# Attention 1: the transposes of a unit ahead of the scores of the unit two later

## The chip, the cores and the metric

The kernel runs on 8 cores of one Trainium2 chip. Each core runs the same program on its own quarter of the queries of one of the two batch entries; nothing is exchanged. The metric is the device time of the slowest core in microseconds (us): the median of several runs. Before the change it is 697.84 (three runs, 696.48 to 698.46).

## The reference

Four layers, each an attention-like block and a feed-forward block, on x of 2 x 256 x 512 with a context of 2 x 512 x 512. The change concerns the attention of the second layer only:

```python
kv = concat([context, latents])              # 512 + 256 = 768 rows
q = (latents @ Wq)  -> 4 kv heads x 8 groups x 128     # 32 heads
k, v = kv @ Wk, kv @ Wv                      # 4 kv heads
scores = einsum('bqhgd,bkhd->bhgqk', q, k) / sqrt(128)
attn = softmax(scores)
out = einsum('bhgqk,bkhd->bqhgd', attn, v) @ Wo
```

## The kernel before

Every engine walks the same list of steps (`walk`, L661) and does of each step what is its own. An engine is in order: a step's instruction waits for its semaphores, and what stands behind it in the list waits too. So the order of the list, written out by hand in `attention1_steps` (L276), is the order on every engine. `Counts` (L214) holds how often each semaphore will have been raised at a step, and so gives the values to wait for.

Attention 1 has 64 units: 32 heads times two tiles of 128 queries. Eight units (four heads) are a group j = 0 to 7, and r = u % 8 is called the unit's place below. For unit u there are these steps:

- **S(u)**: PE multiplies queries and keys, three products of hi and lo parts for 512 and for 256 columns (L969), into one of two score buffers (u % 2); it waits until the exponential of u-2 has read that buffer. VectorE takes the maximum of each row (nbias, L1518).
- **X(u)**: ScalarE takes the exponential into prob (L1300), once the maximum is there. Its row sum is read by a second instruction.
- **R(u)**: VectorE takes the reciprocal of the sum (L1530), GpSimd multiplies prob by it (L1742).
- **T(u)**: PE transposes prob in six pieces, three into each of two banks (L992, L1003). It waits for GpSimd's result of R(u), and for each bank until it was handed back. ScalarE copies each bank to PT_hi (L1307), VectorE writes the rest PT_lo (L1352), and its end hands the bank back.

In the loop (L301) step u does S(u+2), T(u), perhaps a weight piece, X(u+2), then the filler of its place, perhaps a late weight piece, and R(u+2). The filler of the places is: 0 PV (probabilities times values, for the last four units of the group before); 1 and 2 one Wo (output weights) each; 3 the first q product of the next group; 4 nothing; 5 PV; 6 the second q product and a Wo; 7 a Wo. Results of PV, q and key products go to ScalarE for the hi part (OX_hi, QX_hi, KX_hi) and then to VectorE for the lo part; a Wo is added to X by VectorE (L1548). Group 0 has no PV at place 0 and no Wo at places 1 and 2, but a value product at 0 and a key product at 1. Groups 3 and 5 have key products also at places 2 (512 columns) and 4 (256 columns). The last group has no q, and its loop ends with place 5; T(62), four Wo, T(63) and a PV follow.

A weight piece is 512 columns: ScalarE copies w_hi (L1222), VectorE writes w_lo (L1496). At places 2 and 6 it is late, behind the filler and ahead of R; at the others it is early, between T and X. In group 0 some places have two.

Of the kernel before, what the change touches and what calls it, by code (L numbers as in the profile page):

```python
# [134 lines left out]
def split(load, n=1):  # L135
    return [(k, load, i, n) for i in range(n) for k in ("HI", "LO")]
# [107 lines left out]
def turned(block):  # L244
    return [("xnT", tt) for tt in range(tiles_of(block))]
# [30 lines left out]
def attention1_steps():  # L276


    units = 8 * GROUPS
    per_kv = units // KV_HEADS[2]  # L280

    def brought(load, n):

        parts = split(load, n)
        return [[("W", load), *parts[0:2]], *[parts[i:i + 2] for i in range(2, 2 * n, 2)]]

    def early(r):
        return first[u][1] if u in first else pieces.pop(0) if pieces and r not in (2, 6) else []

    def late(r):  # L290
        return first[u][0] if u in first else pieces.pop(0) if pieces and r in (2, 6) else []

    out = [("begin",), ("V", 0, 0), ("V", 1, 0), *turned(2), ("V", 2, 0), ("K", 0, 1), ("q", 0, 0), ("V", 3, 0), ("W", ("B", "w_o2", 0)),
           ("S", 0), ("S", 1), ("X", 0), ("R", 0), ("X", 1), ("R", 1), ("V", CT, 0), ("q", 0, 1)]
    out_parts = [split(("B", "w_o2", 0), 4)[i:i + 2] for i in range(0, 8, 2)]
    query_parts = brought(("A", "w_q2", 1), 4)
    first = {0: (query_parts[0], []), 1: (query_parts[2], query_parts[1]), 2: (out_parts[0], query_parts[3]),
             3: ([], out_parts[1]), 4: ([], out_parts[2]), 5: ([], out_parts[3])}
    pieces = []
    beside = {0: [("V", CT + 1, 0)], 1: [("K", 1, 1)]}  # L300
    for u in range(units - 2):  # L301
        j, r = divmod(u, 8)
        more = j + 1 < GROUPS
        out += [("S", u + 2), ("T", u), *early(r), ("X", u + 2)]
        if r == 0 and j:
            out += [("PV", 2 * j - 1)]
        if r == 1 and j:
            out += [("Wo", 2)]
        if r == 2 and j:
            out += [("Wo", 3)]  # L310
        if r == 3 and more:
            out += [("q", j + 1, 0)]
        if u % per_kv in (per_kv - 6, per_kv - 4) and per_kv < u < units - per_kv:
            out += [("K", u // per_kv + 1, (u % per_kv - per_kv + 6) // 2)]
        out += beside.get(u, [])
        if r == 5:
            out += [("PV", 2 * j)]
        if r == 6:
            out += [*([("q", j + 1, 1)] if more else []), ("Wo", 0)]
        if r == 7:  # L320
            out += [("Wo", 1)]

        if r == 2 and j:
            pieces = brought(("B", "w_o2", j), 4)
        if r == 6 and j + 2 < GROUPS:
            pieces = brought(("A", "w_q2", j + 2), 4)
        if r == 6 and j + 2 == GROUPS:
            pieces = brought(("A", "w_ex", 0), 4)
        out += [*late(r), ("R", u + 2)]

    return out + [("W", ("B", "w_ex", 1)), ("W", ("A", "w_ex", 2)), ("T", units - 2), ("Wo", 0), ("T", units - 1), ("Wo", 1), ("PV", 2 * GROUPS - 1),
                  ("Wo", 2), ("bn", 3, 0), ("Wo", 3), ("xn", 3, 0), ("bn", 3, 1)]
# [103 lines left out]
def blocks_of_steps(blocks):  # L436
    return [start_steps(), ffn_steps(), attention1_steps(), experts_steps(), attention2_steps(), ffn2_steps(),
            cross_steps(), router_steps()][:blocks]
# [1399 lines left out]
```

## Time and profile before

| what | before |
|---|---|
| median of three runs | 697.84 us |
| profiled execution, its own time | 695.71 us |
| its span, slowest core (1) | 693.9 us |
| spans of the other cores | 680.0 to 690.9 us |
| PE busy | 659.6 us, 95% of the span |
| VectorE (DVE) busy | 447.1 us, 64% |
| ScalarE (ACT) busy | 340.2 us, 49% |
| GpSimd (POOL) busy | 119.0 us, 17% |
| one PT_hi copy (L1307), mean of 160 | 0.490 us |
| one transpose (L1003), mean of 480 | 0.275 us |
| granted clock of PE, every 20 us of 100 to 360 | 1.00 |

The page describes one profiled execution on its slowest core. Attention 1 fills about 96 to 375 us of the span. Matmuls are pipelined, so a record is longer than the distance to the next one: where PE has no gap, the time of a step is read from start to start. Records of VectorE and ScalarE overlap a little in the same way. In a timeline row the brackets say how long the engine was idle before it and what it then waited for.

### The profile page before, as it was taken

How to read it: one execution, taken by the hardware profiler on the slowest of the kernel's cores; microseconds unless marked ns; L12 is line 12 of the kernel's file. 1: busy time of each engine (PE TensorE's matmuls, PEld its weight loads, DVE VectorE, ACT ScalarE, POOL GpSimd, SP SyncE). 2: the span in 40 equal slices, each digit the busy share in tenths (PEclk: the TensorE clock that was granted, in tenths of full speed). 3: DMA queues.
4: the chain of work that ended last, by engine and by line, in shares of the span. 5: the costliest groups of instructions: out<-in, count | busy, mean ns of one | idle time of the engine just before them, and what ended most of it. 6: DMA issues, size and time to landing. Idle time of an engine off the chain costs nothing.

```text
span 693.9 us, 10206 instructions; the slowest of 8 cores (680.0 to 693.9 us)
## 1 busy us (share of the span) xinstructions
PE 659.6 (95%) x3846; PEld 552.8 (80%) x3846; DVE 447.1 (64%) x830; ACT 340.2 (49%) x746; POOL 119.0 (17%) x122
## 2 busy tenths in 40 slices
PE   6899899999999999999999999998998999889996
PEld 2599688888888888898886788886887889758763
DVE  5777738777776777677785768324455438667623
ACT  3556527666655566566573344535557447411101
POOL 1100011222212122122221000001331236500000
PEclk9999999999999999999999999999999999999999
DMA  7567401111111111111103343135232455576910
GB/s 216 165 189 209 178 1 62 61 62 61 61 62 61 62 61 61 62 60 63 61 0 122 122 181 123 60 90 215 70 120 115 182 166 199 154 280 205 298 52 8
DMA packets 15632, 79.49 MB, mean 115 GB/s; under 512 B 2336, under 2 KB 2592, under 8 KB 8544
## 3 DMA queue, kind: packets, MB, share of 16 engines
q1 hardware_dynamic: 15584, 78.84, 34.2%
q8 instruction: 31, 0.51, 0.3%
q14 instruction: 17, 0.14, 0.1%
HBM read 78.70 MB, written 0.13 MB: 114 GB/s over the span
## 4 chain that ended last, share of the span: by engine, by line
PE 69%; DVE 12%; DMA 8%; issue 5%; ACT 3%; POOL 2%; SPq 0%; POOLq 0%; ACTq 0%; DVEq 0%
PE banks L752 16%; PE banks L754 15%; PE banks L753 15%; PE banks L1003 6%; PE banks L770 5%; PE banks L959 3%; PE banks L774 2%; DMA scale<-in_scale_w 2%; DMA raw_C<-in_w_k 2%; DMA pk<-in_packed_w 1%; DVE w_A_lo L1496 1%; PE banks L1034 1%; DVE PT_lo L1352 1%; DVE w_B_lo L1496 1%; DMA raw_B<-in_w_v 1%
## 5 line engine op out<-in xcount | busy, mean ns | idle before, releaser
L1742 POOL TENSOR_SCALAR prob<-prob,rinv 128x768 f32<-128x768 f32 x80 | 72.5, 909 | 346.2 <-DVE rinv L1530 346.2
L1307 ACT ACTIVATE PT_hi<-banks 128x384 fp32r<-128x384 f32 x160 | 70.0, 490 | 55.8 <-PE banks L1003 55.5
L1352 DVE TENSOR_TENSOR PT_lo<-banks,PT_hi 128x384 fp32r<-128x384 f32 x160 | 80.9, 546 | 0.7 <-ACT PT_hi L1307 0.7
L1003 PE MATMUL banks<-ident,prob 128*128 128x128 f32 x480 | 66.9, 275 | 5.7 <-DVE PT_lo L1352 4.9
L1003 PEld LDWEIGHTS banks<-ident,prob 128*128 128x128 f32 x480 | 54.0, 140 | 10.2 <-issue 6.1
L1300 ACT ACTIVATE prob<-banks,nbias 128x768 f32<-128x768 f32 x64 | 58.0, 907 | 4.0 <-DVE nbias L1518 3.3
L1518 DVE TENSOR_REDUCE nbias<-banks 128x1 f32<-128x768 f32 x64 | 59.9, 938 | 0.0
L752 PE MATMUL banks<-KX_hi,QX_hi 128*128 128x512 f32 (+1 forms) x160 | 56.0, 350 | 0.0
L753 PE MATMUL banks<-KX_lo,QX_hi 128*128 128x512 f32 (+1 forms) x160 | 54.3, 339 | 0.0
L754 PE MATMUL banks<-KX_hi,QX_lo 128*128 128x512 f32 (+1 forms) x160 | 54.3, 339 | 0.0
L752 PE MATMUL banks<-PT_hi,VX_hi 128*128 128x512 f32 (+1 forms) x144 | 53.2, 369 | 0.0
L754 PE MATMUL banks<-PT_hi,VX_lo 128*128 128x512 f32 (+1 forms) x144 | 51.2, 355 | 0.0
L753 PE MATMUL banks<-PT_lo,VX_hi 128*128 128x512 f32 (+1 forms) x144 | 51.1, 355 | 0.0
L1222 ACT ACTIVATE w_B_hi<-raw_B 128x512 fp32r<-128x512 f32 (+2 forms) x58 | 47.6, 837 | 3.8 <-PE banks L754 3.5
L752 PE MATMUL banks<-H_hi,w_A_hi 128*128 128x256 f32 x168 | 48.5, 289 | 0.8 <-DVE w_A_lo L1496 0.7
L754 PE MATMUL banks<-H_hi,w_A_lo 128*128 128x256 f32 x168 | 47.2, 281 | 0.0
L753 PE MATMUL banks<-H_lo,w_A_hi 128*128 128x256 f32 x168 | 47.1, 281 | 0.0
L1723 POOL TENSOR_TENSOR rstd<-var,neg_half 128x1 f32<-128x1 f32 x13 | 8.3, 637 | 208.9 <-DVE var L1387 208.9
L1222 ACT ACTIVATE w_A_hi<-raw_A 128x512 fp32r<-128x512 f32 (+2 forms) x47 | 36.4, 784 | 15.1 <-PE banks L774 7.5
L1496 DVE TENSOR_TENSOR w_A_lo<-raw_A,w_A_hi 128x512 fp32r<-128x512 f32 (+2 forms) x46 | 39.7, 870 | 6.0 <-ACT w_A_hi L1222 6.0
L1496 DVE TENSOR_TENSOR w_B_lo<-raw_B,w_B_hi 128x512 fp32r<-128x512 f32 (+2 forms) x46 | 39.7, 869 | 4.7 <-ACT w_B_hi L1222 4.7
L1352 DVE TENSOR_TENSOR OX_lo<-banks,OX_hi 128x512 fp32r<-128x512 f32 x16 | 11.1, 691 | 42.7 <-ACT OX_hi L1312 42.7
(292 smaller groups left out, 1602.4 us busy)
## 6 DMA issues: line engine op xcount, KB each, us to landing
raw_B<-in_w_o SPq DMA_DIRECT2D x15, 1024.0 KB, 5.0
raw_A<-in_w_q SPq DMA_DIRECT2D x12, 1024.0 KB, 5.0
scale<-in_scale_w SPq DMA_DIRECT2D x6, 1024.0 KB, 13.0
raw_A<-in_w_ex SPq DMA_DIRECT2D x4, 1024.0 KB, 6.1
raw_B<-in_w_ex SPq DMA_DIRECT2D x4, 1024.0 KB, 6.1
raw_C<-in_w_k SPq DMA_DIRECT2D x3, 1024.0 KB, 10.6
raw_A<-in_w_gu SPq DMA_DIRECT2D x6, 512.0 KB, 3.5
raw_Q<-in_w_q SPq DMA_DIRECT2D x3, 1024.0 KB, 7.6
```

The lines of the kernel that those rows point to most:

```text
L752: nc.tensor.matmul(o, a[0], b[0], start=start, stop=False)
L753: nc.tensor.matmul(o, a[0], b[1], start=False, stop=False)
L754: return nc.tensor.matmul(o, a[1], b[0], start=False, stop=stop)
L770: nc.tensor.matmul(o, a[p], b[q], start=i + j == 0, stop=False)
L1003: m = nc.tensor.transpose(t[:, m_ * P:m_ * P + P], probs(block, u)[:, kk:kk + P], ident[:, :])
L1222: copy(w[slot][0][:, at:end], raw[slot][:, at:end], ACT.Copy).then_inc(sem("hi_" + slot), 1)
L1300: copy(probs(block, u)[:, :], S[u % 2], ACT.Exp, bias=nbias[:, u % 4:u % 4 + 1], scale=scale, accum_out=rsum[:, u % 4:u % 4 + 1]).then_inc ...
L1307: copy(turned_probs(block, u, 0, half), src, ACT.Copy).then_inc(sem("hi"), 1)
L1352: tt_(dst, src, f32(hi_), ALU.subtract).then_inc(sem(done), 1)
L1496: tt_(w[slot][1][:, at:end], raw[slot][:, at:end], f32(w[slot][0][:, at:end]), ALU.subtract)\
L1518: nc.vector.reduce_max(nbias[:, u % 4:u % 4 + 1], S[u % 2], AX.X, negate=True).then_inc(sem("bias"), 1)
L1742: nc.gpsimd.tensor_scalar(p[:, :], p[:, :], rinv[:, u % 4:u % 4 + 1], 1.0, ALU.mult, ALU.mult)\
```

## The change

In the loop of attention 1 the two steps S(u+2) and T(u) change places, so on every engine T(u) comes first.

```diff
     for u in range(units - 2):
         j, r = divmod(u, 8)
         more = j + 1 < GROUPS
-        out += [("S", u + 2), ("T", u), *early(r), ("X", u + 2)]
+        out += [("T", u), ("S", u + 2), *early(r), ("X", u + 2)]
         if r == 0 and j:
             out += [("PV", 2 * j - 1)]
```

The loop runs for u = 0 to 61. PE and VectorE have work in both steps; ScalarE has work in T only, GpSimd and SP in neither. No wait changes its value: what S waits for is counted in X and in q and key products, and what T waits for in R and T.

## Rows read from the trace of the kernel before

**Rows 1.** Waits, 90 to 370 us: engine, line waited for: us, times, longest.
```profile
PE banks L1003 <- DVE PT_lo L1352: 1.6, 3, 1.1
...
ACT prob L1300 <- DVE nbias L1518: 3.3, 3, 2.5
```

**Rows 2.** Timeline of PE, group 4, places 3 to 5: start, us, engine, line, what.
```profile
254.53 0.36 PE L752 MATMUL banks<-H_hi,w_A_hi 128*128 128x256 f32 x1
...
257.47 0.39 PE L752 MATMUL banks<-KX_hi,QX_hi 128*128 128x512 f32 x1
...
258.52 0.82 PE L1003 MATMUL banks<-ident,prob 128*128 128x128 f32 x6
259.09 0.48 PE L752 MATMUL banks<-KX_hi,QX_hi 128*128 128x512 f32 x1
...
260.52 0.92 PE L1003 MATMUL banks<-ident,prob 128*128 128x128 f32 x6
261.20 0.49 PE L752 MATMUL banks<-PT_hi,VX_hi 128*128 128x512 f32 x1
```

**Rows 3.** Timeline of ScalarE, VectorE and GpSimd, same stretch.
```profile
257.67 0.60 ACT L1286 ACTIVATE QX_hi<-banks 128x512 fp32r<-128x512 f32 x1 [0.91 <-PE banks L754]
...
258.30 0.69 DVE L1501 SCALAR_TENSOR_TENSOR QX_lo<-banks,QX_hi 128x512 fp32r<-128x512 f32 x1 [1.36 <-ACT QX_hi L1286]
258.91 0.15 DVE L1530 RECIPROCAL rinv<-rsum 128x1 f32<-128x1 f32 x1
258.98 0.94 DVE L1518 TENSOR_REDUCE nbias<-banks 128x1 f32<-128x768 f32 x1
259.83 1.01 DVE L1352 TENSOR_TENSOR PT_lo<-banks,PT_hi 128x384 fp32r<-128x384 f32 x2
...
259.15 0.91 POOL L1742 TENSOR_SCALAR prob<-prob,rinv 128x768 f32<-128x768 f32 x1 [3.59 <-DVE rinv L1530]
```

**Rows 4.** Timeline, group 0 and its start: pairs of ScalarE and VectorE.
```profile
99.49 0.90 ACT L1300 ACTIVATE prob<-banks,nbias 128x768 f32<-128x768 f32 x1 [2.49 <-DVE nbias L1518]
...
100.52 0.16 DVE L1530 RECIPROCAL rinv<-rsum 128x1 f32<-128x1 f32 x1 [1.06 <-ACT prob L1300]
...
113.89 0.94 DVE L1518 TENSOR_REDUCE nbias<-banks 128x1 f32<-128x768 f32 x1
...
114.87 0.90 ACT L1300 ACTIVATE prob<-banks,nbias 128x768 f32<-128x768 f32 x1 [0.41 <-DVE nbias L1518]
...
115.76 0.62 ACT L1222 ACTIVATE w_B_hi<-raw_B 128x512 fp32r<-128x512 f32 x1
...
116.41 0.69 DVE L1496 TENSOR_TENSOR w_B_lo<-raw_B,w_B_hi 128x512 fp32r<-128x512 f32 x1
```

**Rows 5.** Timeline, group 4, place 2: a Wo and its sum.
```profile
251.43 0.47 PE L770 MATMUL banks<-w_B_hi,OX_hi 128*128 128x512 f32 x1
...
253.11 0.69 DVE L1548 TENSOR_TENSOR X<-banks,X 128x512 f32<-128x512 f32 x1
```

**Rows 6.** Timeline, the last T of the stage behind GpSimd.
```profile
369.61 0.91 POOL L1742 TENSOR_SCALAR prob<-prob,rinv 128x768 f32<-128x768 f32 x1 [4.58 <-DVE rinv L1530]
...
370.57 0.88 PE L1003 MATMUL banks<-ident,prob 128*128 128x128 f32 x6
```

**Rows 7.** Timeline, group 7: end of its first PV, start of its second.
```profile
351.27 0.39 PE L752 MATMUL banks<-KX_hi,QX_hi 128*128 128x512 f32 x1
...
351.47 0.60 ACT L1312 ACTIVATE OX_hi<-banks 128x512 fp32r<-128x512 f32 x1 [2.20 <-PE banks L754]
...
352.10 0.69 DVE L1352 TENSOR_TENSOR OX_lo<-banks,OX_hi 128x512 fp32r<-128x512 f32 x1 [2.71 <-ACT OX_hi L1312]
...
363.71 0.48 PE L752 MATMUL banks<-PT_hi,VX_hi 128*128 128x512 f32 x1
```

**Rows 8.** PE in attention 2: a wait, and the window behind it (engines' busy, PEclk, DMA).
```profile
475.90 0.48 PE L752 MATMUL banks<-w_C_hi,H_hi 128*128 128x512 f32 x1 [2.89 <-DVE qvar L1510]
...
476.00:480.00 4.00, 4.00 (x12) 3.15 (x13) 2.30 (x6) 2.42 (x6) 1.45 (x2) 0.62 0.71 250
```

## The prediction

> **What bounds the kernel now.** I read the page first (it is in the table above), then the waits of PE in the stage of attention 1, then the timeline engine by engine over places 3 to 5 of one group of eight units. PE is the bound: in this stage it waits for VectorE's PT_lo three times, 1.6 us in all, the longest 1.1 us [rows 1]. That is nearly all that a better order could win here. The timeline shows a regular step. q runs from 254.53 to 257.47 (2.94). S starts at 257.47, T at 258.52, the next S at 259.09; S and T together cost 1.62, or 1.69 with the 0.07 to 0.08 that the first matmul after a T takes longer (0.48 for 0.39) [rows 2]. What the reader is to see is how little runs between a late link and the PE that needs it. In group 4, place 3 is q and place 4 has nothing but S and T. The q result is copied by ScalarE at 257.67 and by VectorE at 258.30, the reciprocal comes at 258.91, GpSimd scales the probabilities from 259.15 to 260.06 [rows 3]. The T of place 5 needs them. It starts at 260.52, though the S ahead of it ends at 260.22 (259.09 and 1.05 and 0.08): there it waited not for GpSimd but for the bank, which PT_lo, begun at 259.83 behind the maximum of 258.98, hands back [rows 2, 3].
>
> **The change part by part.** Nothing is added or removed: 62 times S(u+2) and T(u) change places, on PE and on VectorE; ScalarE, GpSimd and SP keep their order, as they do nothing for S, and no DMA is moved past a queue. Three edges move.
>
> (1) On PE, T(u+2) loses one S of cover. Between the end of what place r multiplies and T(u+2) there stood S, T, next filler, S; now it is T, S, next filler. This S is 1.05 long (257.47 to 258.52) [rows 2].
>
> (2) On VectorE the maximum of S(u+2) comes behind both PT_lo(u). As the exponential waits for the maximum and ScalarE is in order, PT_hi(u+1) queues behind exp(u+2). Before, maximum, PT_hi and PT_lo overlapped; now they form a ring. Its links: PT_hi to its PT_lo 0.53 (the copy 0.49 on the page, and a signal); second PT_lo 0.47 later, the maximum 0.46 after that (a pair holds VectorE 0.93: its record of 1.01 less an overlap of 0.08, as the 0.94 of a maximum is followed after 0.85); maximum to exponential 0.98 (113.89 to 114.87); exponential to ScalarE's next work 0.89 (114.87 to 115.76) [rows 3, 4]. Sum 3.33 a step, against 3.10 for PE in a place with one Wo: 1.69 plus its 1.41, for the Wo starts at 251.43 and its result reaches VectorE 1.68 later [rows 5].
>
> (3) The bank of T comes free earlier, by up to the 0.85 of the maximum. This is the gain: the 1.6 us, and some 0.28 at place 5 of five groups [rows 1, 2].
>
> The other links, each once. Weight piece on ScalarE to the one on VectorE 0.65 (115.76 to 116.41); less the same overlaps, 0.1 and 0.08, it holds ScalarE 0.52 and VectorE 0.61. Exponential to reciprocal 1.03 (99.49 to 100.52) [rows 4]. Result of q visible 3.14 after its start, to VectorE 0.63, to the reciprocal 0.61, to GpSimd 0.24, GpSimd 0.91 [rows 2, 3]; GpSimd's end to PE 0.05 (369.61 + 0.91 to 370.57) [rows 6].
>
> Now the walk for a plain group, zero at the end of its first PV, where both engines have had time to catch up; place r has T(8 + r) and S(10 + r). The copies of PV come at 0.20 and 0.83 (351.27 to 351.47 and 352.10) [rows 7], the reciprocal at 1.44. Place 1: PT_hi from 0.70, PT_lo 1.51 to 2.44, maximum 2.44, exp(11) 3.42; VectorE goes on with a weight piece (3.29 to 3.89), the Wo sum (to 4.57), the reciprocal; GpSimd is done at 5.73. PE: T 0, S, Wo; next T at 3.10. Place 2: PT_hi only at 4.30 (behind exp), PT_lo 4.82 to 5.75, maximum 5.75, exp(12) 6.73, Wo sum to 7.28, late weight piece on ScalarE at 7.61 and VectorE 8.26 to 8.86, reciprocal, GpSimd done 10.02. PE's next T at 6.20 needs 5.78: passes. Place 3: PT_hi 8.13, PT_lo 8.93 (behind the reciprocal) to 9.86, maximum 9.86, exp(13) 10.84. PE: S to 7.89, q to 10.83. The q result is there at 11.03, but ScalarE is in exp(13) until 11.72: copy, 12.35, reciprocal 12.96, GpSimd 13.21 to 14.12, signal 14.17. Place 4: PE's T at 10.83 (needs 10.07) and S end at 12.52. **Place 5's T stands from 12.52 to 14.17: 1.65.** PV starts 1.69 later, at 15.86. Before, PV began 3.73 after q's end (257.47 to 261.20) [rows 2], here 14.56. Net +1.30.
>
> Places 5 to 0: q (2.94) and the two PV (18 matmuls of 512 columns, 4.4 at the rate of q's 24 of 256) are long cover, and the T behind Wo1 of place 7 finds its probabilities 0.3 early. I put nothing there, either way. Who has this spot: groups 1, 2, 4 and 6, so 4 x 1.30 = 5.2. Groups 3 and 5 carry key products at places 2 and 4; at q's rate the one at 4 (12 of 256) lasts 1.5 and the one at 2 (12 of 512) 2.9. The second lets the ring catch up ahead of place 3, the first stands ahead of T of place 5, which then passes by 0.3: 0. Group 7 has no q: T of place 4 needs 10.07 and is reached at 7.89 (2.18 lost), T of place 5 needs exp(13) 10.84 + 1.03 + 0.24 + 0.91 + 0.05 = 13.07, reached at 11.76 (1.3 lost); PV starts at 14.76 against 12.44 before (351.27 to 363.71) [rows 7]: +2.3. Group 0 has the T of place 3 without any filler ahead of it. It waits already, the 1.1 of [rows 1]; taking group 7's 2.18, that is +1.1; its place 5 is a plain one, +1.3; places 1 and 2 carry two weight pieces each, VectorE 0.61 more, of which I count 0.5. Together +2.9.
>
> Sum: 5.2 + 2.3 + 2.9 = **+10.4 us**. The gain of (3) is inside, as I compared with starts that contain these waits. The stage behind is covered: its next weights are asked for some 3 us later, by VectorE's lag, but are split only after the two last T, the last PV and four Wo. The profiled execution took 695.7 (span 693.9 and 1.8 around it), so 706.1; it lies 2.1 under the median 697.84 of the runs, and the forecast is set against that median: **708.2**. Its own range is 705 to 712.
>
> **A rule weighed against a row.** In attention 2 PE waits 2.89 us for qvar. Over the 4 us behind that wait the granted clock is 0.62 [rows 8], so for about three quarters of them PE ran at the lower level, 1.2 instead of 2.4 GHz, and 4 x 0.38 = 1.5 us were lost. The wait of 1.1 [rows 1] is followed by nothing of the kind: the clock is 1.00 throughout the stage (table above). My waits of 1.3 to 2.2 lie between the two; five of the eight are nearer the 1.1, and I take the clock as kept. The Trainium skill, "TensorE: Matmul & The Clock Gate", section "HAM oscillation — how this bites in real kernels", says that waits repeated in a loop can put the clock down afresh in every pass. The row of the 2.89 wait agrees; no row here shows it for shorter ones. By the rule the time is that of the first rival.
>
> **The rivals.** *The clock falls too.* For: the 2.89 row. Against: the row of 1.1. If it falls after each of seven waits the price is 7 x 1.5 = 10.5, hence 718.7; after the three longest, 4.5, hence 712.7. Chance 0.13.
>
> *No ring.* If the maximum is not much delayed, the q copy starts at 11.03, and place 5's T can go at 13.47 instead of 14.17. Then a plain group costs 0.6 (2.4 for four) and groups 0 and 7 perhaps half of 5.2: +5.0, 702.8. For it: VectorE is idle for 1.4 to 2.7 before its q and PV copies, which lets it recover [rows 3, 7]; against it: places 1 and 2 give it only 3.1 each for work of 3.1. Chance 0.15.
>
> *Faster.* Were the early bank what counts, the 1.6, five times 0.3 and a little at group 7 would go: -3.3, 694.5. It decides if GpSimd's probabilities are there within 1.69 of q's end; the rows give 2.6 (257.47 to 260.06) [rows 3]. I see no way, and give it 0.04.
>
> *No effect within 0.3%.* The freed bank gives back what the late T loses, wait for wait: 697.8. Against: the two sizes, 3.3 and 10.4, would have to meet. Chance 0.06.
>
> **How the numbers follow.** Forecast 0.62, clock 0.13, no ring 0.15, faster 0.04, no effect 0.06. 0.3% (2.1 us) is about what a measurement of this kernel can tell from no change. Slower by more: 0.62 + 0.13 + 0.15 = 0.90; same 0.06; faster 0.04. The range takes in the forecast, most of the no-ring case and the first step of the clock case: 702 to 714.
>
> **What would show it.** Right: in the waits of PE, the T line (L1003) now waits for GpSimd's prob, some eight times, 1.3 to 2.2 each, at place 5 of groups 0, 1, 2, 4, 6 and places 4 and 5 of group 7, and none at place 5 of groups 3 and 5; ScalarE's exp waits for nbias in nearly every step, where it now waits three times [rows 1]. Step (2) is wrong if ScalarE's q copy at place 3 starts 0.2 behind PE's last matmul, as before. The prediction is wrong if the T line waits as little as before, or if PEclk falls below 1.00 in the stage.

## The result and the profile after

The changed kernel takes 711.31 us (median of four runs, 708.15 to 713.42) against 697.9: ratio 1.019, 95% interval 1.0153 to 1.0228. A second measurement of the same order (below) gave 1.0167 (1.013 to 1.0204). It is slower, as forecast, since both intervals lie above 1; whether by as much as 2% they leave open. The 711.3 us lie in the range of 702 to 714 and 3.1 above the forecast of 708.2. The profiled execution took 709.5, its slowest core 707.7.

I compare stages, because the whole time scatters by several us between runs. The stage of attention 1 is read from the first S to the first transpose of the next stage:

| | eight cores, us |
|---|---|
| before | 286.3 to 286.5 |
| after | 297.0 to 297.7 |
| forecast | 286.4 + 10.4 = 296.8 |

The waits of PE and ScalarE in the stage, columns as in [rows 1]:

```profile
PE banks L1003 <- POOL prob L1742: 12.9, 8, 2.5
...
ACT prob L1300 <- DVE nbias L1518: 86.7, 63, 2.5
```

And on the page of after, the busy times and the transposes (busy, mean ns, idle before and its releaser):

```profile
PE 667.0 (94%) x3845; PEld 557.8 (79%) x3846; DVE 450.2 (64%) x830; ACT 338.1 (48%) x746; POOL 119.0 (17%) x122
...
L1003 PE MATMUL banks<-ident,prob 128*128 128x128 f32 x480 | 67.6, 278 | 16.4 <-POOL prob L1742 12.9
```

Against [rows 1] the three waits of T for PT_lo (1.6 us) are gone, and eight waits for GpSimd's prob (12.9 us) have come; they are 12.9 of the 16.4 us that the page has as idle before the transposes. ScalarE's exponential waited three times for the maximum; now it does 63 times of 64. The waits for prob are the loss (the sum is at the end, under the total), those for the maximum the ring.

A plain group, number 1, places 1 to 5, in the timeline of after; first PE, then ScalarE, VectorE and GpSimd. They answer to [rows 2, 3]:

```profile
144.49 0.81 PE L1003 MATMUL banks<-ident,prob 128*128 128x128 f32 x6
...
152.41 0.28 PE L752 MATMUL banks<-H_hi,w_A_hi 128*128 128x256 f32 x1
...
155.26 0.82 PE L1003 MATMUL banks<-ident,prob 128*128 128x128 f32 x6
155.83 0.48 PE L752 MATMUL banks<-KX_hi,QX_hi 128*128 128x512 f32 x1
...
158.69 0.87 PE L1003 MATMUL banks<-ident,prob 128*128 128x128 f32 x6 [1.55 <-POOL prob L1742]
...
160.47 0.40 PE L752 MATMUL banks<-PT_hi,VX_hi 128*128 128x512 f32 x1
...
151.23 0.90 ACT L1300 ACTIVATE prob<-banks,nbias 128x768 f32<-128x768 f32 x1 [1.57 <-DVE nbias L1518]
...
155.36 0.90 ACT L1300 ACTIVATE prob<-banks,nbias 128x768 f32<-128x768 f32 x1 [1.34 <-DVE nbias L1518]
...
156.25 0.59 ACT L1286 ACTIVATE QX_hi<-banks 128x512 fp32r<-128x512 f32 x1
...
153.46 1.00 DVE L1352 TENSOR_TENSOR PT_lo<-banks,PT_hi 128x384 fp32r<-128x384 f32 x2
154.38 0.95 DVE L1518 TENSOR_REDUCE nbias<-banks 128x1 f32<-128x768 f32 x1
...
156.87 0.69 DVE L1501 SCALAR_TENSOR_TENSOR QX_lo<-banks,QX_hi 128x512 fp32r<-128x512 f32 x1 [0.95 <-ACT QX_hi L1286]
157.48 0.15 DVE L1530 RECIPROCAL rinv<-rsum 128x1 f32<-128x1 f32 x1
...
157.73 0.90 POOL L1742 TENSOR_SCALAR prob<-prob,rinv 128x768 f32<-128x768 f32 x1 [3.18 <-DVE rinv L1530]
```

Zero is the T of place 1, at 144.49. PT_lo of place 3 begins at 8.97, the maximum behind it at 9.89, exp(13) at 10.87, the q copy at 11.76 (it follows exp with no gap, though q's result is there at 11.06, its start at 7.92 and 3.14 more), GpSimd at 13.24, T of place 5 at 14.20, PV at 15.98. Read from the bottom up, each row begins where the one that it waits for has ended.

### The profile page after: what moved, and what is told of

Its sections match the earlier page's. It is cut to its first block, busy times and chain, and to the rows that moved or that the text cites. A ratio compares the mean times of both kernels' runs of the same rounds, so it can differ in the third digit from the quotient of the medians.

```text
span 707.7 us, 10205 instructions; the slowest of 8 cores (694.4 to 707.7 us)
## 1 busy us (share of the span) xinstructions
PE 667.0 (94%) x3845; PEld 557.8 (79%) x3846; DVE 450.2 (64%) x830; ACT 338.1 (48%) x746; POOL 119.0 (17%) x122
## 4 chain that ended last, share of the span: by engine, by line
PE 61%; DVE 17%; issue 7%; ACT 6%; DMA 6%; POOL 2%; SPq 0%; ACTq 0%; POOLq 0%; DVEq 0%
PE banks L752 14%; PE banks L754 14%; PE banks L753 14%; PE banks L1003 5%; PE banks L770 4%; PE banks L959 3%; DVE PT_lo L1352 2%; DMA scale<-in_scale_w 2%; DVE nbias L1518 2%; PE banks L774 2%; ACT prob L1300 2%; DMA raw_C<-in_w_k 1%; DVE w_B_lo L1496 1%; DVE w_A_lo L1496 1%; ACT w_B_hi L1222 1%
## 5 line engine op out<-in xcount | busy, mean ns | idle before, releaser
L1003 PE MATMUL banks<-ident,prob 128*128 128x128 f32 x480 | 67.6, 278 | 16.4 <-POOL prob L1742 12.9
L1003 PEld LDWEIGHTS banks<-ident,prob 128*128 128x128 f32 x480 | 56.5, 142 | 26.4 <-POOL prob L1742 15.4
L752 PE MATMUL banks<-KX_hi,QX_hi 128*128 128x512 f32 (+1 forms) x160 | 61.0, 381 | 0.0
L1222 ACT ACTIVATE w_A_hi<-raw_A 128x512 fp32r<-128x512 f32 (+2 forms) x47 | 36.6, 786 | 13.4 <-PE banks L774 7.5
## 6 DMA issues: line engine op xcount, KB each, us to landing
raw_C<-in_w_k SPq DMA_DIRECT2D x3, 1024.0 KB, 10.5
```

The source lines that it names most:

```text
L752: nc.tensor.matmul(o, a[0], b[0], start=start, stop=False)
L1003: m = nc.tensor.transpose(t[:, m_ * P:m_ * P + P], probs(block, u)[:, kk:kk + P], ident[:, :])
L1222: copy(w[slot][0][:, at:end], raw[slot][:, at:end], ACT.Copy).then_inc(sem("hi_" + slot), 1)
```

## The experiments

All of them use one helper, so that an engine can have an order of its own. `first(engine, u)` is the line that differs; r is the place, j the group. Line numbers of these kernels are a few higher (T is L1009, R on GpSimd L1748, the S products L758).

```diff
-        out += [("S", u + 2), ("T", u), *early(r), ("X", u + 2)]
+        pair = [("T", u), ("S", u + 2)] if first(engine, u) else [("S", u + 2), ("T", u)]
+        out += [*pair, *early(r), ("X", u + 2)]
```

My theory has two parts: PE reaches T of place 5 one S (1.05) sooner, and the maximum behind PT_lo makes a ring that delays the probabilities. The rivals are that one of the two does it alone, that every place loses a little, or that PE's clock is the cause.

### The new order on VectorE alone

```diff
+    return engine == "dve"
```

> T ahead of S in the order of VectorE alone; PE keeps S ahead of T. The stage of attention 1, from the first S to the first transpose of the next stage, is 286.4 us before and 297.3 to 297.7 with the whole change. Theory (lost cover and ring, both): PE has its S of cover back, but the maximum still stands behind PT_lo, so ScalarE's exp waits for nbias in nearly every step. Worked as in the prediction: T of place 5 in a plain group waits 1.2 instead of 1.55, the group costs 0.9 more than before; group 7 about 1.9, group 0 about 2. Stage about 294, total about +7.5. Rival A (only PE's lost cover counts): stage 284 to 286.4, no wait of T left. Rival B (only VectorE's order counts): stage 297.5, as with the whole change.

Stage 294.2 to 296.1, where about 294 was expected; the core on which PE's clock stayed at 1.00 (6) has 294.2. Ratio 1.0116 (1.0054 to 1.0178). The waits, and T of place 5 in group 1:

```profile
PE banks L1009 <- POOL prob L1748: 5.8, 6, 1.2
PE banks L758 <- ACT prob L1306: 1.9, 3, 1.0
...
ACT prob L1306 <- DVE nbias L1524: 78.9, 63, 2.5
...
159.47 0.88 PE L1009 MATMUL banks<-ident,prob 128*128 128x128 f32 x6 [0.91 <-POOL prob L1748]
```

Rival A falls: PE's order is that of before, and 8 to 10 us are lost all the same (7.8 where the clock was kept). The ring alone does it: 63 waits for the maximum, and T at place 5 waits 0.91. Rival B falls too, as 1 to 3 us of the loss are missing (2.8 where the clock was kept in both, 294.2 against 297.0).

### The new order on PE alone

```diff
+    return engine == "pe"
```

> T ahead of S in the order of PE alone; VectorE takes the maximum first, as before. Theory: the maximum now waits for an S that ends later, and both PT_lo stand behind it, so the bank comes back late: T waits 0.3 to 0.4 for PT_lo at places with one Wo (7, 1, 2), and about 1.8 at place 5. A plain group costs about 2.5, the two with key products about 1, group 0 about 3, group 7 about 3.5: stage about 304, total about +18, and the waits of T are for PT_lo. Rival (the order on VectorE is what makes the loss, PE's lost cover alone is 1.05 in a few places): stage 286.4 plus 0.6 for each of five groups and some 2 for the last, about 291.

Stage 306.8 to 307.0, ratio 1.0273 (1.0246 to 1.0301): 20.5 us, the worst of all, and 3 above what I had worked out. The waits at place 5 of a plain group are 1.6 and those behind one Wo 0.2. The 3 us are in the stretches for which I had put nothing: from the PV of place 5 to the PV of place 0 it is 15.3 us instead of 14.9, seven times.

```profile
PE banks L1009 <- DVE PT_lo L1358: 17.5, 30, 1.6
...
DVE nbias L1524 <- PE banks L760: 25.1, 58, 1.0
```

VectorE now stands idle for an S that comes late, with PT_lo behind it, so PE waits 30 times for the bank. To move T on both engines is cheaper than to move it on PE alone, so the two halves don't add: 20.5 and 8 to 10 apart, 11 together.

### S first again at place 5

```diff
+    return r != 5
```

> The whole change, but at place 5 of every group S stays ahead of T, on all engines. Theory: place 5 is where the cover is short, and S gives back its 1.05: the wait of T falls to about 0.5 in groups 0, 1, 2, 4, 6 and to nothing in group 7. Six times 1.05: stage 297.5 - 6.3 = about 291, total about +5. Rival (every place loses a little, place 5 only shows it): the stage stays at 296 to 297 and the waits move to the next T.

Stage 290.7 to 290.8 on the five cores where PE's clock stayed at 1.00, 291.5 on one where it fell once and 292.6 on two where it fell twice; ratio 1.0073 (1.0045 to 1.0101).

```profile
157.75 0.87 PE L1009 MATMUL banks<-ident,prob 128*128 128x128 f32 x6 [0.50 <-POOL prob L1748]
```

The wait of 1.55 is 0.50, the difference is the S of 1.05, and no new wait came elsewhere. With the clock kept the stage is 6.2 shorter than the 297.0 of the whole change, for six times 1.05. The rival of a small loss at every place falls.

### S first again at places 1 and 2

```diff
+    return r not in (1, 2)
```

> The whole change, but at places 1 and 2 of every group S stays ahead of T on all engines, so that the ring of maximum, exponential and PT copies doesn't form ahead of the q product; places 3, 4 and 5 keep T ahead, and so the lost cover. Theory (cover and ring): in a plain group exp(13) is done before q's result is there, so T of place 5 waits the time without the ring, 13.47 - 12.52 = 0.95, recorded as about 0.85 instead of 1.55; four groups save 0.7 each, group 7 about 1.9, group 0 about 1.5. Stage 297.5 - 6.2 = about 291. Rival (lost cover alone makes the wait): the waits of T at place 5 stay at 1.55 and the stage at 297.

Stage 291.0 to 291.2 on seven cores, and 292.6 on the one where the clock fell. Place 5 has its lost cover in full here, yet T waits half as long, as the q copy isn't held up:

```profile
PE banks L1009 <- POOL prob L1748: 5.7, 7, 1.1
PE banks L1009 <- DVE PT_lo L1358: 2.2, 1, 2.2
...
157.43 0.87 PE L1009 MATMUL banks<-ident,prob 128*128 128x128 f32 x6 [0.76 <-POOL prob L1748]
```

So at T of place 5 the ring is worth 1.55 - 0.76 = 0.8, and what is left is lost cover: with the S given back too (next experiment) nothing waits there. The stage explains 4.7 us, the whole time (ratio 1.0119, 1.009 to 1.0149) is 8.3 longer, and 6.2 by the lower end of its interval; the 1.5 us or more between them stay open.

### Both undone: S first at places 1, 2 and 5

```diff
+    return r not in (1, 2, 5)
```

> The whole change, but at places 1, 2 and 5 of every group S stays ahead of T on all engines; T is early at places 0, 3, 4, 6 and 7 only. Theory (ring and lost cover are two parts that add): in a plain group the probabilities for T of place 5 are there at 13.47 and PE reaches it at 13.57, so the wait is gone, group cost 0; group 7 keeps about 1, group 0 about 1. Stage about 288.4, total about +2. Rival (early T costs something at every place): stage 290 or more.

Stage 285.1 on four cores and 286.6 to 286.7 on the other four; ratio 1.0008 (0.9982 to 1.0035). The two values are the clock: on the other four it fell behind the wait of 2.16 in group 0, and as no wait of T stands behind it in that group, it cost its whole 1.5 us. The theory holds and its number was 2 to 3 us too high: I had left 1 us each with groups 0 and 7, which cost 0.4 and 0 with the clock kept. In group 1 PV of place 0 to PV of place 5 takes 18.2 us, where it is 18.7 before and 20.1 with the whole change. Of these 0.5 the early bank is 0.25 (last experiment); 0.1 is also won in groups 3 and 5, where no bank was waited for, and comes back before the next PV of place 0; the rest isn't taken apart.

```profile
115.84 0.92 PE L1009 MATMUL banks<-ident,prob 128*128 128x128 f32 x6 [2.16 <-DVE PT_lo L1358]
...
359.06 0.88 PE L1009 MATMUL banks<-ident,prob 128*128 128x128 f32 x6 [0.82 <-POOL prob L1748]
```

These two, in groups 0 and 7, are all the waits of T that are left. On core 2, one of those where the clock fell, the stretch behind the first is

```profile
116.00:119.00 3.00, 3.00 (x13) 2.71 (x12) 2.45 (x6) 1.47 (x4) 0.91 (x1) 0.50 0.49 153
```

with PE always busy (columns as in [rows 8]: PEclk is 0.50). T ahead of S at places 0, 3, 4, 6 and 7 costs a plain group nothing.

### The reciprocal ahead of the q product

```diff
         out += [*pair, *early(r), ("X", u + 2)]
+        ahead = r == 3 and more
+        if ahead:
+            out += [("R", u + 2)]
```

(and no second R behind the filler; T ahead of S everywhere)

> The whole change, and at place 3 the reciprocal and GpSimd's multiplication (R) stand ahead of the q product in the list, not behind it. Theory: T of place 5 waits because R stands behind the late q copy. Now R follows exp(13) directly: 10.84 + 1.03 + 0.24 + 0.91 + 0.05 = 13.07 against 12.52 where PE stands: the wait falls from 1.55 to about 0.5 in groups 1, 2, 4, 6 and by 1.1 in group 0, group 7 unchanged. Stage 297.5 - 5.3 = about 292. Rival (the ring alone is the bound, PE would wait at another place): the stage stays at 297.

Missed: stage 294.6 to 295.7 on seven cores (297.6 on one), not 292; ratio 1.0144 (1.0082 to 1.0207). The probabilities are ready early enough, but T of place 5 then waits for the other thing that it needs. VectorE, GpSimd and PE of this kernel, group 1, on core 3:

```profile
158.28 1.01 DVE L1361 TENSOR_TENSOR PT_lo<-banks,PT_hi 128x384 fp32r<-128x384 f32 x2
...
157.44 0.91 POOL L1751 TENSOR_SCALAR prob<-prob,rinv 128x768 f32<-128x768 f32 x1 [2.10 <-DVE rinv L1539]
...
158.97 0.92 PE L1012 MATMUL banks<-ident,prob 128*128 128x128 f32 x6 [1.05 <-DVE PT_lo L1361]
```

GpSimd is done at 158.35, but PT_lo of place 4 starts at 158.28 behind the q copy, and its bank is back 0.69 later. I had worked out the first condition and not the second. Each wait went from 1.55 to 1.05 (in group 0 from 1.77 to 1.26); five of them are 2.5 us, and the two cores where the clock was kept have 294.6 against 297.0, 2.4 less.

### Useless matmuls in the two longest waits

```diff
                     turned_at[u] = c.at("t_done", 2)
+                    if block == 2 and u in (3, 60):
+                        warm(bank_g(), 8)
```

(T ahead of S everywhere)

> The whole change, and in the two longest waits of T (group 0 place 3, 2.5 us, and group 7 place 4, 2.0 us) PE runs eight matmuls of 512 columns whose result is not used, 8 x 0.215 = 1.7 us. Theory (the clock falls behind a wait of 2 us, and S and T at half clock pushed PV of group 7 from 14.76 to 15.56): the granted clock stays 1.00 there, and the last group gets 0.8 shorter; stage 296.7 where it was 297.5. Rival (the clock falls for another reason): 0.50 is seen again at that place, and the stage stays.

In the first profile of the whole change the clock did fall in group 7. The windows give busy times of PE, PEld, DVE, ACT, POOL, then PEclk, DMA share and GB/s:

```profile
369.17 0.88 PE L1003 MATMUL banks<-ident,prob 128*128 128x128 f32 x6 [2.02 <-POOL prob L1742]
...
372.18 1.54 PE L1003 MATMUL banks<-ident,prob 128*128 128x128 f32 x6 [0.46 <-POOL prob L1742]
```

```profile
370.00:371.00 1.00, 1.00 (x5) 0.75 (x4) 0.54 (x2) 1.00 (x3) 0.00 (x0) 0.62 0.00 0
371.00:372.00 1.00, 0.71 (x4) 0.42 (x2) 0.78 (x3) 1.00 (x3) 0.78 (x1) 0.50 0.00 0
372.00:373.00 1.00, 0.82 (x4) 0.82 (x5) 1.00 (x2) 0.21 (x1) 0.12 (x1) 0.50 0.00 0
```

About 1.1 us behind the end of the wait of 2.02 (0.62 is a quarter of that microsecond at full clock), PE runs at the lower level, 1.2 GHz; the six transposes take 1.54 instead of 0.88. The next wait for prob shrinks from 1.08 to 0.46 by this, so it swallows a part. With the useless matmuls the same place is:

```profile
368.90 1.90 PE L801 MATMUL banks<-ones_bf 128*128 128x512 bf16 x8
371.07 0.88 PE L1011 MATMUL banks<-ident,prob 128*128 128x128 f32 x6 [0.28 <-POOL prob L1750]
374.08 0.87 PE L1011 MATMUL banks<-ident,prob 128*128 128x128 f32 x6 [1.08 <-POOL prob L1750]
```

The clock is 1.00 in the whole stage on all eight cores now. The stage is 296.9 to 297.1, where it was 297.0 to 297.7: the clock's part is 0.7 us at most (I had expected 0.8), and the other 10.6 are waits. The whole time has the ratio 1.0179 (1.0144 to 1.0214), from two runs. In the two executions of the whole change with a trace, 14 of 16 cores have the clock down once, 6 in group 0 and 8 in group 7, and over the 216 us between (134 to 350) it is 1.00 on all 16.

### The whole change once more

> The whole change once more. The stage of attention 1 should last 297.3 to 297.7 again. What it is for is the time outside that stage: in the first profile of the change the experts' stage lasted 56.3 to 59.7, against 54.5 to 56.1 in every other kernel so far, with PE busy and its clock below 1.00 in places. If the change causes that, it comes again on all cores, and the total is 13 above before; if not, that stage lasts 54.5 to 56.1 and the total is about +11.

Stage 297.0 to 297.7 again, ratio 1.0167. The experts' stage, 56.3 to 59.7 in the first profile, is 54.5 to 56.1 here, as in the other kernels. So the order doesn't bring it by itself. In the first profile the clock was low there with PE busy all the time (core 4), which no row explains:

```profile
412.00:416.00 4.00, 4.00 (x17) 3.34 (x16) 2.36 (x2) 1.21 (x2) 0.00 (x0) 0.81 0.43 180
```

### VectorE's order alone where PE waits for the bank

```diff
+    return engine == "dve" and (r == 4 and j not in (3, 5) or u in (2, 59))
```

> The order of before, except that VectorE alone does PT_lo ahead of the maximum at seven steps: place 4 of groups 0, 1, 2, 4, 6, and place 2 of group 0 and place 3 of group 7 (u = 4, 12, 20, 36, 52, 60 has place 4 too, 2 and 59). PE keeps S ahead. Theory: before, T behind an empty place waited for the bank, not for the probabilities; PT_lo can start at 259.58 in place of 259.83 in group 4, so 0.25 is won there. Five times 0.25, and about 0.3 in group 7; group 0 stays bound by its weight piece. Stage 286.4 to about 284.8, total -1.6 (0.2%). Rival: the maximum that is late there delays the exponential and the reciprocal for a later T and takes it back: stage 286.4 or more.

(The steps are u = 4, 12, 20, 36, 52, 60 and 2, 59: eight, not seven.) Stage 285.9, ratio 1.0004 (0.9989 to 1.002): 0.5 shorter than before, a third of the 1.6 that I expected. The gain at place 5 is as worked out (0.25 a group), but group 7 has two such steps in a row and makes a small ring: it takes 17.3 us instead of 16.7. S waits there for the exponential:

```profile
361.55 0.47 PE L758 MATMUL banks<-KX_hi,QX_hi 128*128 128x512 f32 x1 [1.43 <-ACT prob L1306]
```

With only the five steps in groups 0, 1, 2, 4 and 6:

```diff
+    return engine == "dve" and r == 4 and j in (0, 1, 2, 4, 6)
```

> The order of before, except that VectorE alone does PT_lo ahead of the maximum at place 4 of groups 0, 1, 2, 4 and 6. Group 4 of the run with seven such steps had T of place 5 1.76 behind T of place 4 instead of 2.00, and lost 0.7 in group 7, where S then waited 1.43 for the exponential. Theory: without the steps in group 7 all five gains of 0.24 stay: stage 286.4 - 1.2 = 285.2, total -1.2 (0.17%), at the edge of what can be measured. Rival: the gain was of group 7's side and the stage stays at 285.9 or more.

Stage 285.0 to 285.2, as expected, so 1.3 us shorter than before on every core. The whole time: 694.28 against 695.0, ratio 0.9988 (0.9968 to 1.0008). What the stage shows is too small to be shown in the whole. PV to PV in a plain group is 18.47 here and 18.72 before: this 0.25 is edge (3) by itself, at five places, as no other order was moved.

## Why the prediction was right, and where it was off

**The bound.** I had said that nearly nothing was to be won, since PE waited 1.6 us in this stage. These waits did go, and the rows of the change had to be read for what would come.

**Lost cover, edge (1).** Right in place and size: S first at place 5 alone brings back 1.05.

**The ring, edge (2).** Right. The walk gave exp(13) 10.84, GpSimd 13.21, T of place 5 14.17, PV 15.86; measured 10.87, 13.24, 14.20, 15.98. The order on VectorE alone makes the ring, and S first at places 1 and 2 takes it away.

**Who pays.** PV to PV in plain groups: 18.7 before, 20.1 after, +1.37 for 1.30. Groups 3 and 5: 22.5 both times, so 0 as forecast. Group 7 where the clock held: 16.66 before, 19.00 after, +2.34 for 2.3. Group 0, from the first S to its PV: 26.9 before, 29.8 after where the clock held, +2.9 for 2.9. That this sum is exact is luck in part: the wait at place 3 was 2.5 and not 2.2, so +1.4 for 1.1, and the rest, place 5 and the weight pieces, +1.5 for 1.8.

| term | forecast | measured |
|---|---|---|
| groups 1, 2, 4, 6 | 5.2 | 5.5 |
| group 7 | 2.3 | 2.3, or 3.0 where the clock fell |
| group 0 | 2.9 | 2.9 |
| groups 3, 5 | 0 | 0 |

**The gain, edge (3).** Inside the sum, as said. VectorE's order alone at place 4 shows it by itself: 0.25 at place 5 of each of five groups, for the 0.28 of the prediction.

**The clock: the step that failed.** I took it as kept, a term of 0, and had named a clock below 1.00 in the stage as a sign that the prediction is wrong. That sign came: the clock fell on nearly every core, once, behind one of the two longest waits (2.0 and 2.5) and never behind those of 1.55. It cost 0.3 to 0.7 of the stage, as the wait behind it takes the rest; where no wait stands behind it, with both losses undone, it cost 1.5, the price that I had put on a fall. The rival had three falls at 4.5 or seven at 10.5: wrong in number, and in price for these places. The Trainium skill that I had weighed ("TensorE: Matmul & The Clock Gate", section "HAM oscillation — how this bites in real kernels") has the clock fall afresh in every pass of a loop whose wait is long enough. Here the waits of 1.55, one in each of four groups, left it at 1.00, and it fell behind waits that come once, as does the 2.89 of [rows 8]; a fall repeated pass by pass is shown by no run here.

**The total.** On core 6 of the first profile, where the clock held, the eight waits for prob are 13.5 us. Less the 1.6 of waits that went and five times the 0.25 of edge (3) that is about 10.7, and the stage is 10.6 longer. Over all cores the stage explains 10.6 to 11.3 of the 13.4 us of the first measurement and of the 11.7 of the second (1.0167 of 697.9). The rest of the first is partly the clock of 0.81 in its profile, in the experts' stage and behind 650 us; for the other runs, of which there is no trace, it stays open.

## What to carry to other kernels

When two steps of a hand-written order are exchanged, count for each consumer what its producer's chain has as cover, from the step that reads back to the step that writes: the place with the shortest filler decides, here one empty place in eight. Look at each engine's queue for a ring (maximum behind copy, exponential behind maximum, copy behind exponential), since it may run longer than the bound engine's step. And an order can differ by engine: the worst order here was the change on PE alone, and the only one with a stage shorter than before on every core and as forecast, by 1.3 us, was VectorE's alone at five places.

## What the runs showed of the hardware

The same wait of 2.01 to 2.02 in group 7 was followed by a granted clock of 0.50 on eight cores and of 1.00 on the other eight of the two executions of the whole change. Where it had fallen in group 0, it did not in group 7; but in the kernel with S first at place 5 it fell in both on two cores, so the one doesn't keep off the other. In the second measurement core 2 kept it; its windows behind the wait:

```profile
371.00:372.00 1.00, 0.74 (x7) 0.74 (x8) 1.00 (x2) 0.28 (x1) 0.20 (x1) 1.00 0.00 0
372.00:373.00 1.00, 1.00 (x8) 0.85 (x7) 0.91 (x2) 0.66 (x1) 0.00 (x0) 1.00 0.00 0
```

The length of one wait doesn't decide it either. With PE's order alone T waits 1.6 us eight times, and the clock stays at 1.00 in the stage on all eight cores. With VectorE's order alone it fell in group 7 on four cores behind three shorter waits close together; the last two of them on core 1:

```profile
365.43 0.87 PE L1009 MATMUL banks<-ident,prob 128*128 128x128 f32 x6 [0.94 <-POOL prob L1748]
...
367.33 0.47 PE L758 MATMUL banks<-KX_hi,QX_hi 128*128 128x512 f32 x1 [1.03 <-ACT prob L1306]
```

There the granted clock is 1.00 over 366 to 367 us and 0.50 over 368 to 369. What decides is not shown.

I had also not expected that PE's clock could read 0.81 over 4 us in which PE was never idle. In that profile it does so three times on each of the eight cores, twice in the experts' stage and once behind 650 us, for 15 us at a time on cores 0 to 3 and for 4 to 8 on cores 4 to 7. None of the other eleven profiles has it, that of the same kernel run again included.
